# Attention layer of a graph network: ScalarE builds the transposed one-hots, and VectorE compares the other one-hots tile by tile

### What does this kernel compute?

```python
def _L2_gnn_ref(feat, W, al, ar, src, dst):
    n = feat.shape[0]                       # 50000 nodes, 64 features
    h = feat @ W
    el = (feat @ al)[:, 0]
    er = (feat @ ar)[:, 0]
    e = el[src] + er[dst]
    e = jnp.where(e >= 0, e, 0.01 * e)
    seg_max = jax.ops.segment_max(e, dst, num_segments=n)
    w = jnp.exp(e - seg_max[dst])
    seg_sum = jax.ops.segment_sum(w, dst, num_segments=n)
    w = w / seg_sum[dst]
    return jax.ops.segment_sum(w[:, None] * h[src], dst, num_segments=n)
...
x = _layernorm(x + _L2_gnn_ref(x, L2_gnn_W, L2_gnn_al, L2_gnn_ar, src, dst), axis=-1)
```

### What does the change do?

The comparison for `hotT` leaves VectorE. ScalarE makes the same numbers in two passes in place: the absolute value of (entry minus partition number), then relu(1 - that). It does so one step ahead, behind its copies of the step. The comparison for `hot` stays on VectorE, but as ten instructions, each of which compares a row of node numbers with one column. The rest of the diff makes the negative partition number once and counts one semaphore on.

```diff
+        minus = sb(ctx, "minus", [S, 1])
...
+        s_apart = sem(ctx, "s_R")
...
+                def one_hots_T(b):
+                    act.wait_ge(s_rel[b % 2], 16 * (b // 2 + 1))
+                    act.activation(hotT[:, b % 2, :], hotT[:, b % 2, :], ACT.Abs, bias=minus[:, 0:1]).then_inc(s_apart, 1)
+                    act.wait_ge(s_apart, b + 1)
+                    act.activation(hotT[:, b % 2, :], hotT[:, b % 2, :], ACT.Relu, bias=1.0, scale=-1.0).then_inc(s_hotT, 1)
+                act.wait_ge(s_pen, 1)
+                one_hots_T(0)
                 for st in range(STEPS):
                     b = st - LB
...
                         copy_aggregates(b)
                     if st % 2 == 0 and 2 <= st <= NBATCH:
                         copy_alpha(st // 2 - 1)
+                    if st + 1 < NBATCH:
+                        one_hots_T(st + 1)
                     if b >= 2 and b % 2 == 0:
                         normalise(b // 2 - 1)
...
-                def one_hots_T(b):
-                    dve.wait_ge(s_rel[b % 2], 16 * (b // 2 + 1))
-                    dve.tensor_scalar(hotT[:, b % 2, :], hotT[:, b % 2, :], k.part[0:S, 0:1], None, ALU.is_equal).then_inc(s_hotT, 1)
-
                 def one_hots(b):
                     if b >= 2:
                         dve.wait_ge(s_A, 2 * b - 2)
-                    dve.tensor_tensor(hot[:, b % 2, :, :], wide(k.iota_s[:, :].unsqueeze(1), [K, B, S]),
-                                      wide(k.w_rel[:, b * B:(b + 1) * B].unsqueeze(2), [K, B, S]), ALU.is_equal).then_inc(s_hot, 1)
+                    for u in range(B):
+                        t = b * B + u
+                        ins = dve.tensor_scalar(hot[:, b % 2, u, :], k.iota_s[:, :], k.w_rel[:, t:t + 1], None, ALU.is_equal)
+                    ins.then_inc(s_hot, 1)
...
+                dve.tensor_scalar(minus[:, :], k.part[0:S, :], -1.0, None, ALU.mult).then_inc(s_pen, 1)
                 node_terms(0)
-                one_hots_T(0)
                 dve.memset(cont[:, :, :], 0.0).then_inc(s_pen, 1)
...
                     if st + 1 < NBATCH:
                         node_terms(st + 1)
-                        one_hots_T(st + 1)
                     if 0 <= b + 1 < NBATCH:
                         one_hots(b + 1)
```

More of the change, by code:

```diff
@@ L1887, in polish @@
                     dve.scalar_tensor_tensor(shift[:, g % 2, :], mv[:, g % 2, :, 0], -1.0, r, ALU.mult, ALU.mult).then_inc(s_scale, 1)
+                dve.tensor_scalar(minus[:, :], k.part[0:S, :], -1.0, None, ALU.mult).then_inc(s_pen, 1)
                 node_terms(0)
-                one_hots_T(0)
                 dve.memset(cont[:, :, :], 0.0).then_inc(s_pen, 1)
                 dve.wait_ge(s_relp, 16)
-                dve.wait_ge(s_pen, 1)
+                dve.wait_ge(s_pen, 2)
                 dve.tensor_tensor(cont[:, :, 1:K], relp[:, :, 1:K], relp[:, :, 0:K - 1], ALU.is_equal).then_inc(s_pen, 1)
-                dve.wait_ge(s_pen, 2)
+                dve.wait_ge(s_pen, 3)
                 dve.tensor_scalar(pen[:, :, :], cont[:, :, :], -1.0, BIG, ALU.add, ALU.mult).then_inc(s_pen, 1)
-                dve.wait_ge(s_pen, 3)
+                dve.wait_ge(s_pen, 4)
                 for st in range(STEPS):
```

### What does the profiler show before the change?

The page is one execution under the profiler, slowest core; times in us unless marked ns, Lnnn a source line. Parts: engine busy times, 40 slices in busy tenths (PEclk is TensorE's granted clock), DMA queues, the critical chain, the costliest instruction groups (busy, mean ns, idle before and its releaser), DMA issues. The chain is left out here.

```text
span 4957.6 us, 76068 instructions
## 1 busy us (share of the span) xinstructions
PE 4088.2 (82%) x20837; PEld 3297.1 (67%) x21013; DVE 3389.1 (68%) x10242; ACT 1945.5 (39%) x5057; POOL 2597.6 (52%) x2655
## 2 busy tenths in 40 slices
PE   7946999989899979999857777749888888888883
PEld 4525988988888857777656677636666666666662
DVE  7863454457777746777667777725777777777775
ACT  0001111111111126777613333324666666666665
POOL 0006777766666647777577777634333334333320
PEclk9975555555555559999955555557778778778785
DMA  4032433433333324445333333221111112111110
GB/s 110 0 110 61 88 86 87 88 77 79 79 79 79 80 58 108 115 113 114 89 92 93 97 97 98 69 52 38 40 44 45 45 44 45 44 45 45 44 28 17
DMA packets 776727, 349.11 MB, mean 70 GB/s; under 512 B 664395, under 2 KB 723495, under 8 KB 773955
## 3 DMA queue, kind: packets, MB, share of 16 engines
q1 hardware_dynamic: 441343, 197.74, 16.3%
q0 software_dynamic: 82112, 84.18, 7.8%
q10 hardware_dynamic: 253000, 64.01, 5.9%
HBM read 255.81 MB, written 89.86 MB: 70 GB/s over the span
## 5 line engine op out<-in xcount | busy, mean ns | idle before, releaser
L1111 POOL DMA_INDIRECT rows<-scaled,w_src x1000 | 949.5, 949 | 408.1 <-issue 300.7
L1697 POOL DMA_INDIRECT rows<-x,w_src x500 | 564.6, 1129 | 191.4 <-issue 151.4
L2055 POOL DMA_INDIRECT rows<-x,w_src x500 | 551.5, 1103 | 133.7 <-issue 127.9
L1435 POOL DMA_INDIRECT rows<-x,w_src x500 | 472.0, 944 | 212.8 <-issue 122.8
L1289 ACT ACTIVATE aT<-pA 64x500 f32<-64x500 f32 x200 | 116.0, 580 | 1007.7 <-PE pA L1257 1007.7
L2052 POOL COPY rows<-w_attr 128x8 f32<-128x8 f32 x125 | 34.2, 274 | 859.0 <-PE pR L2087 802.3
L2107 PE MATMUL pY<-wyv,rowsT 67*128 67x393 f32 x1000 | 452.6, 582 | 0.0
L1257 PE MATMUL pA<-hot,rows 128*64 128x100 f32 x2000 | 380.4, 376 | 79.1 <-DVE hot L1306 62.9
L1257 PEld LDWEIGHTS pA<-hot,rows 128*64 128x64 f32 x2000 | 322.5, 224 | 107.2 <-issue 96.7
L2336 DVE TENSOR_TENSOR prod<-pY,xd 128x390 f32<-128x390 f32 x250 | 140.3, 561 | 359.5 <-ACT value L2193 359.3
L1270 PE MATMUL pC<-wa,aT 64*100 64x64 f32 x2000 | 378.7, 372 | 0.0
(11 more groups left out here) (311 smaller groups left out, 8717.1 us busy)
## 6 DMA issues: line engine op xcount, KB each, us to landing
hotT<-rel_rows SPq DMA_DIRECT2D x100, 500.0 KB
stackT<-in_edge_T_dram SPq DMA_DIRECT2D x500, 56.0 KB
rows<-x,w_src POOLq DMA_INDIRECT x1500, 3.0
rows<-scaled,w_src POOLq DMA_INDIRECT x1000, 2.4
xin<-in_x_dram ACTq DMA_DIRECT2D x100, 125.0 KB
hidden<-y SPq DMA_DIRECT2D x100, 125.0 KB
scaled<-y SPq DMA_DIRECT2D x100, 125.0 KB
xin<-hidden ACTq DMA_DIRECT2D x100, 125.0 KB
```

The lines of the kernel that those rows point to most:

```text
L1111: pool.indirect_dma_start(self.rows[:, h, u, 0:D], None, self.table, bass.IndirectOffsetOnAxis(ap=self.k.w_src[:, t:t + 1].bitcast(U32), a ...
L1435: pool.indirect_dma_start(rows[:, b % RB, u, :], None, x, bass.IndirectOffsetOnAxis(ap=k.w_src[:, t:t + 1].bitcast(U32), axis=0)).then_inc ...
L1697: pool.indirect_dma_start(rows[:, b % RB, u, :], None, x, bass.IndirectOffsetOnAxis(ap=k.w_src[:, t:t + 1].bitcast(U32), axis=0)).then_inc ...
L2055: pool.indirect_dma_start(rows[:, q % RQ, u, 0:D], None, x, bass.IndirectOffsetOnAxis(ap=k.w_src[:, t:t + 1].bitcast(U32), axis=0)).then_i ...
```

### How long did it take before?

| | before |
|---|---|
| time, median of 3 runs | 4942.83 us (4939.18 to 4973.67) |
| the profiled execution: time; span | 4960.03 us; 4957.6 us |
| attention layer in it: first and last comparison for `hotT` | 2488.7 us and 3190.3 us |
| attention layer in it: first and last comparison for `hot` | 2531.8 us and 3216.7 us |
| busy over the whole span | TensorE 82%, VectorE 68%, GpSimd 52%, ScalarE 39% |

### What was predicted before the run?

GpSimd's gather queue was taken to bound the attention layer; some 67 us of gather excess at the two comparisons, less 12 us that stay, gave 55 us saved: 4888 us, range 4855 to 4940.

### Faster or slower?

The kernel now needs 1.0% less time.

| | before | after |
|---|---|---|
| time, median (range) of 6 runs each | 4958.25 us (4923.87 to 5019.11) | 4896.17 us (4882.89 to 4910.1) |
| ratio after to before | | 0.9895, 95% interval 0.9854 to 0.9937 |
| profiled execution: span | 4957.6 us | 4892.5 us |
| attention layer: first to last gather | 715.7 us | 653.6 us |
| attention layer: mean gather; all gathers | 1129 ns; 564.6 us | 1005 ns; 502.7 us |

The account below looks back on a forecast made before the run.

Parts of the forecast that it names:

- GpSimd's queue of gathers bounds the layer: Attention layer: 500 gathers take 564.6 us, with 151.4 us of issue gaps, together 716 us of about 730 us.
- the two large comparisons on VectorE lengthen gathers: Attention layer, comparisons for hotT and hot: gathers exceed by 90 us in all, some 67 us of it at these two.
- the combining sum, holds GpSimd off too, so that 12 us stay: VectorE operation after the second comparison: it also holds GpSimd off, so 12 us of the excess stay.
- ten short compares cost VectorE 2.7 us a step: Comparison for hot on VectorE: ten compares at 0.27 us each, adding 0.7 us net per step, within its slack.
- the ten compares would not hold gathers as the single one did: Comparison for hot on VectorE: nothing was left in the forecast for gathers held by the ten short compares.
- some 20 us would remain if the ten compares held gathers like the single one: Attention layer, fallback case: if the ten compares hold GpSimd off like the single one, only some 20 us of saving remain.
- ScalarE can carry `hotT`: ScalarE gains two passes of about 1.5 us per step in its idle time; TensorE receives hotT about when it did.
- the rival, that late passes delay TensorE: ScalarE's passes delay sums and rows 1 us a step, while ten compares hold GpSimd: about 4990 us; slower, chance 0.05.

### Why was the prediction right in its time, and where steps were wrong?

The time was forecast at 4888 us, from 4942.83 us for the kernel before, and 4896.17 us was measured, with 4958.25 us for before. A saving of 55 us was forecast, and the ratio of 0.9895 makes it 52 us; its interval, 31 to 72 us, leaves open whether that is over 1%. The main cause of the outcome is that the gathers of the attention layer, which GpSimd issues one after the other, became shorter: their sum went from 564.6 to 502.7 us, 61.9 us, and the stretch from the layer's first gather to its last went from 715.7 to 653.6 us, 62.1 us. VectorE had about as much work per step as before.

- **That GpSimd's queue of gathers bounds the layer: right.** In the kernel before and in the changed one, that stretch is the gathers' time plus some 150 us of issue gaps, and it moved by what the gathers moved. With ten useless short compares added per batch to the kernel before, some 95 us more work for VectorE, the time did not change (ratio 1.000, 0.9972 to 1.0027). The stretch, 742.7 us, was 27 us longer, and all of that was in the gathers: 591.6 us, with 152.1 us of gaps. Of the 27 us, 22 lie at the weighting (rows times attention weights, a product of two SBUF tiles), which the added work moved against the gathers.
- **That the two large comparisons on VectorE lengthen gathers: right, and shown.** What gathers lose that start in them or just before them went from 67 to 4 us with the change. With only the comparison for `hot` made tile by tile, the mean gather went from 1129 to 1072 ns and the kernel took 4944.48 us against 4966.44 us for the kernel before on the same chip (ratio 0.9933). With only `hotT` moved to ScalarE the mean was 1107 ns, the stretch 704.4 us, and the time 4938.74 us against the same 4966.44 us (ratio 0.9968, not clear of 1). In the stretch the halves add up to 40 us and the whole to 62 us. Of the difference some 7 us lie at the comparisons, where a gather that waits through the first is caught by the second; the larger part lies at the weighting and two other products of SBUF tiles, which the halves moved against the gathers: the weighting took 14 us more than before with `hot` by tile alone, the other two 4 us more with `hotT` moved alone.
- **That the operation behind the comparisons, the combining sum, holds GpSimd off too, so that 12 us stay: wrong.** The prediction took the 0.8 us between the end of the comparison and the end of a held gather for a further hold. It is better read as the gather's own time, 0.94 us undisturbed: with short compares between the comparison and the sum, a gather ended the same 0.81 us behind the comparison, and in the changed kernel all 22 gathers that began inside the sum took 0.94 to 0.95 us. So the term was too large: of the 67 us at the comparisons 4 stayed, with the ten short compares, and the gathers' sum fell by 61.9 us, not 55. The time, 52 us, does not bear out the 12 us, as its interval holds both sums; that it lies so near to 55 us is luck. The 31 us that all 500 gathers still lose lie for the most part at the weighting and two more products of SBUF tiles, 22 us now and 20 us before the change: a gather that began in one product took 1.25 us.
- **That ten short compares cost VectorE 2.7 us a step: too high.** They cost 1.94 us, by 97.0 us for 500, against 2.08 us for the two operations that went, so the forecast of 0.7 us more was a change of -0.14 us. VectorE had slack for either, so the sum did not feel it.
- **That the ten compares would not hold gathers as the single one did: right, but the prediction did not know on what it hung.** With the same ten short compares written with two tensor operands instead of a tensor and a scalar column, gathers were held to the end of the last one, 3.00 us for one of them, and the kernel took 4981.42 us (ratio to before 1.0047, 1.001 to 1.0083). Cutting the comparison into ten was not enough; the form had to change too.
- **That some 20 us would remain if the ten compares held gathers like the single one: too much.** With the ten in the form that holds gathers nothing remained: the stretch was 733.8 us, 18 us longer than before. With the single comparison kept and only `hotT` moved, 11.3 us of the stretch remained. A gather that had begun 0.37 us before the comparison for `hot` was held to its end as well and took 2.38 us; such gathers make 36 of the 53 us that are lost at it in that kernel.
- **That ScalarE can carry `hotT`: right.** Its two passes took 1.35 and 1.27 us, forecast at about 1.5 us each, and TensorE's wait for `hotT` went from 116.6 to 108.4 us. So the rival, that late passes delay TensorE, did not come about. But the move was not needed for most of the gain: with `hotT` left on VectorE in five pieces, and `hot` by tile, the stretch was 665.6 us, 50.1 us less than before, and the time 4909.86 us against 4946.95 us on the same chip.

The Trainium skill bears on this. Its page SBUF — State Buffer, section Who interferes with whom, says that a VectorE instruction with two inputs in SBUF contends with a GpSimd instruction that reads SBUF, and that one in a two-port mode, which `tensor_scalar` can enter, keeps GpSimd out for the whole instruction. The traces agree: the comparison of two SBUF operands and the products of two SBUF tiles held gathers (1.65 and 1.25 us), the sum with one operand in PSUM did not (0.94 us), and the 1280-column `tensor_scalar` did until it ended (1.33 us); which mode that one ran in no run here shows. The same section recalls a probe in which `tensor_tensor` did not stall a DMA of GpSimd's; here a row of ten held an indirect one, which took 3.00 us instead of 0.94 us, and the measurement decides.

### What carries over to other kernels?

Where GpSimd's gathers set the pace, look at each gather in the timeline that is longer than the median and at what VectorE runs when it starts; the fix may lie in the form of that operation, with no work saved on any engine. Write a comparison with a broadcast column as a tensor against a scalar column rather than as two tensors, and cut a wide one of that kind into pieces; here ten short two-tensor comparisons in a row held gathers as the one long one did. Price such a change by the gathers' sum, and expect operations that shift against the gathers to give or take of their own: the weighting alone took 14 us more in one of these kernels and 22 us more in another.

### What did the runs show of the hardware that was not expected?

- A gather that starts while a two-tensor comparison of SBUF tiles runs ends 0.81 to 0.82 us behind the end of that comparison. In a row of ten (1.81 us) it ends 0.81 us behind the last, and gathers that had begun shortly before took 3.00 us, where an undisturbed one takes 0.94 us. All 38 gathers of the kernel before that started in the comparison for `hotT`, with only the one for `hot` at once behind it, ended 0.82 us behind the second.
- Not every pair in a row does so: of 38 gathers, over five of the kernels, that started in the weighting with a product of two SBUF tiles at once behind it, 37 ended 0.81 to 0.85 us behind the weighting, not behind the product. What sets this pair apart, no run here tells.
- A gather that had begun 0.37 us before such a comparison was held too, and took 2.38 us instead of 0.94 us. Why a gather under way loses that much was not tried.
- Ten comparisons with a scalar column, 1.96 us in a row, cost a gather that starts among them some 0.06 us (1.00 against 0.94 us). What lets GpSimd in between two of these and not between two of the others, no run here tells.
